# A fused eight-block transformer kernel on 8 cores: the routing arithmetic of its expert stages rewritten, and TensorE's lead in two of them changed

## The chip, the cores and the metric

The kernel runs on all 8 cores of one Trainium2 chip. Each core works on its own share: a batch entry's 256 tokens, of which it keeps 128 in the end; the cores exchange nothing. The metric is the time on the device, in microseconds (us), of the slowest core. In the profile the engines are PE (TensorE, with its weight loads as PEld), DVE (VectorE), ACT (ScalarE), POOL (GpSimd) and SP (SyncE, which here only issues transfers).

## What is computed

Eight blocks follow each other, each of the form `x = x + block(layernorm(x))`: an fp8 product, a ternary FFN, an attention over a context, **a top-2 mixture of 8 experts (moe1)**, a latent attention, **a thresholded top-8 mixture of 32 experts (moe2)**, a mixture of 4 experts chosen by token id (moe3), and a last attention with a top-2 mixture of 8 experts (moe4). The change touches the routing of moe1, moe2 and moe4. That of moe2, which is the long one, is:

```python
logits = x @ gate_weight.T                       # 256 tokens x 32 experts
probs = softmax(logits)
top_vals, top_idx = top_k(probs, 8)
renorm = top_vals / clip(sum(top_vals), 1e-12)
cum = cumsum(renorm)
num_keep = minimum(sum(cum < 0.8) + 1, 8)
rw = top_vals * (arange(8) < num_keep)
rw = rw / clip(sum(rw), 1e-12)
combine = sum(one_hot(top_idx, 32) * rw[..., None], axis=1)
# then, for every expert: out += (silu(x @ w_g.T) * (x @ w_u.T)) @ w_d.T * combine[:, e]
```

moe1 and moe4 take the two largest of 8 logits and a softmax over these two. Every expert is computed for every token and weighted, so the work does not depend on the routing's outcome.

## The kernel before

Five instruction streams are written out by hand, one for each engine, joined by semaphores; each engine runs its stream in order. Tokens lie in 2 tiles of 128 (`NT`), the 256 features in 2 slices (`KD`).

**An expert stage** works through `m["N"]` chunks of 128 hidden rows: 11 in moe1, 24 in moe2, 8 in moe3. For every chunk SP loads 128 x 768 weights into one of 8 `raw` slots; ACT rounds them (`high_gate`, `high_down`, L507 and L513); POOL subtracts the rounded part from the whole (`low_gate` L419, 128x512, and `low_down` L425, 128x256), so that TensorE can multiply in three passes. TensorE's `gate_up(c)` (L1007) is 12 matmuls into PSUM bank c % 4; ACT's `moe_silu` takes silu and the other half out to SBUF (L650, L651), then does `high_gate(n + 3)` and `high_down(n + 1)`. TensorE's `down(c)` (L1021) is 6 matmuls that add into bank 7.

**The routing** stands beside this. TensorE's `router` (L987) puts the logits in the first columns of bank 7. VectorE waits for them and runs `route_top2` (moe1, moe4) or `route_threshold` (moe2), a chain of small operations in which each waits for the one before; ACT's `route_exp` takes the exponent once. The chain ends with `normed_cw`, which leaves the weights as three bf16 parts in `cw_parts` (last instruction L1603). TensorE turns them (`turn_cw`, L839), ACT copies them to `cwT` (`turn_back_cw`, L541), TensorE spreads them over the rows of the chunks (`spread_cw`, L851), and only then does VectorE's `moe_hidden` multiply: four operations of 128x512 for every pair of chunks (L1683, L1686, L1691, L1693), the third of which waits until the pair two earlier has been used by `down`.

**The lead.** TensorE runs `LEAD[name]` chunks of `gate_up` before it turns the weights, and stays as many chunks ahead of `down` from there on:

```python
for c in range(1, LEAD[name]):
    gate_up(c)
turn_cw(name)
for i in range(3):
    spread_cw(name, i)
pe.matmul(ps[:, 7, :], ones16[:, :], zero16[0:1, :], ...)
for c in range(m["N"]):
    if 2 <= c and c % 2 == 0 and c // 2 + 2 < pairs(name):
        spread_cw(name, c // 2 + 2)
    if c + LEAD[name] < m["N"]:
        gate_up(c + LEAD[name])
    down(c)
```

ACT does `turn_back_cw` when it comes to chunk `LEAD[name]` in `moe_silu`. Between stages TensorE runs idle products (L822) on zeros.

## Time and profile before

| | us |
|---|---|
| median of 3 runs | 350.09 |
| lowest and highest run | 349.59, 350.82 |
| the profiled execution | 349.88 |
| its span, slowest core (core 0) | 348.1 |
| spans of the 8 cores | 343.0 to 348.1 |

| engine | busy us | share of the span |
|---|---|---|
| PE | 289.8 | 83% |
| PEld | 227.6 | 65% |
| DVE | 218.6 | 63% |
| ACT | 174.9 | 50% |
| POOL | 143.3 | 41% |

The span runs from a core's first to its last instruction; what lies between 348.1 and 349.88 us is outside it. The shares are means over stages of quite different kinds. The stages of core 0 lie, roughly, at 60 to 90 us (moe1), 173 to 241 us (moe2), 246 to 265 us (moe3) and 305 to 346 us (moe4).

### The profile page before, as it was taken

Reading aid. Unit: us, or ns where it says so; the run is one execution under the profiler, and the core shown is the slowest. Engines: PE = TensorE matmul, PEld = TensorE weight load, DVE = VectorE, ACT = ScalarE, POOL = GpSimd, SP = SyncE. Lnnn points to the kernel's source line nnn. Section 1 sums busy time; section 2 is a strip of 40 time slices with the busy share of each in tenths; the row PEclk is TensorE's granted clock in tenths of the full one; section 3 lists DMA queues with packets and bytes.
Section 4 is the critical chain, followed back from the end, with each engine's and each line's share of the span. In section 5 each row is a group of like instructions: output and inputs, shape, how many; then the busy total and the mean of one; then the engine's idle time right before and its main releaser. Section 6 shows DMA issues by size and latency. Waiting matters only on the chain.

```text
span 348.1 us, 5250 instructions; the slowest of 8 cores (343.0 to 348.1 us)
## 1 busy us (share of the span) xinstructions
PE 289.8 (83%) x1827; PEld 227.6 (65%) x1834; DVE 218.6 (63%) x497; ACT 174.9 (50%) x427; POOL 143.3 (41%) x139
## 2 busy tenths in 40 slices
PE   1296797889879785999795999998698897899997
PEld 0133554879558564676495799995595675478885
DVE  4799648377667979263589766657567596353121
ACT  1677464854124274354686266640642556176742
POOL 2010004676103525000559488870452810049980
PEclk9999989999998898599989699999989999999999
DMA  7999800369600000000116346438008100277500
GB/s 154 252 311 324 278 8 0 95 173 276 199 2 0 0 2 1 1 2 1 45 47 198 120 134 176 130 94 300 0 2 285 78 1 2 89 275 257 195 0 17
DMA packets 13565, 39.37 MB, mean 113 GB/s; under 512 B 2603, under 2 KB 4139, under 8 KB 13323
## 3 DMA queue, kind: packets, MB, share of 16 engines
q1 hardware_dynamic: 13539, 39.04, 36.4%
q8 instruction: 15, 0.25, 0.3%
q14 instruction: 11, 0.09, 0.1%
HBM read 38.90 MB, written 0.13 MB: 112 GB/s over the span
## 4 chain that ended last, share of the span: by engine, by line
PE 49%; DVE 22%; ACT 4%; issue 4%; POOL 4%; DVEq 0%; ACTq 0%; POOLq 0%
PE ps L1007 11%; PE ps L1021 8%; PE ps L1258 6%; PE ps L1274 4%; PE ps L1098 2%; DVE big L1775 2%; PE ps L1143 2%; POOL rounded L419 2%; PE ps L1132 2%; PE ps L1182 2%; PE ps L851 2%; DVE mxq L1761 1%; PE ps L1117 1%; DVE big L1726 1%; DVE rounded L1691 1%
## 5 line engine op out<-in xcount | busy, mean ns | idle before, releaser
L419 POOL TENSOR_TENSOR rounded<-raw,rounded 128x512 fp32r<-128x512 f32 (+1 forms) x43 | 50.8, 1184 | 56.0 <-ACT rounded L507 56.0
L1007 PE MATMUL ps<-x_hi,rounded 128*128 128x256 f32 x312 | 54.5, 299 | 2.2 <-POOL rounded L419 1.7
L1007 PEld LDWEIGHTS ps<-x_hi,rounded 128*128 128x128 f32 x312 | 45.5, 203 | 4.4 <-issue 2.7
L413 POOL TENSOR_TENSOR rstd<-rtmp,neghalf 128x2 f32<-128x2 f32 (+1 forms) x10 | 7.4, 738 | 95.9 <-DVE rtmp L1314 72.4
L1021 PE MATMUL ps<-rounded 128*128 128x256 f32 x258 | 39.2, 294 | 4.3 <-DVE rounded L1691 4.3
L1021 PEld LDWEIGHTS ps<-rounded 128*128 128x128 f32 x258 | 34.8, 197 | 6.2 <-issue 3.3
L650 ACT ACTIVATE big<-ps 128x256 f32<-128x256 f32 x43 | 16.6, 386 | 35.0 <-PE ps L1007 34.8
L425 POOL TENSOR_TENSOR rounded<-raw,rounded 128x256 fp32r<-128x256 f32 x43 | 31.7, 737 | 3.5 <-ACT rounded L513 3.5
L1007 PE MATMUL ps<-x_lo,rounded 128*128 128x256 f32 x156 | 32.7, 293 | 0.0
L822 PE MATMUL ps<-zero,ident 128*128 128x512 bf16 x113 | 27.6, 397 | 0.5 <-issue 0.2
L1007 PEld LDWEIGHTS ps<-x_lo,rounded 128*128 128x128 f32 x156 | 25.5, 200 | 0.1
L507 ACT CAST rounded<-raw 128x512 fp32r<-128x512 f32 (+1 forms) x43 | 25.1, 594 | 0.0
L1683 DVE TENSOR_TENSOR ps<-ps,big 128x512 f32<-128x512 f32 (+1 forms) x22 | 15.0, 680 | 15.5 <-PE ps L851 9.4
L1691 DVE CAST rounded<-ps 128x512 fp32r<-128x512 f32 (+1 forms) x22 | 15.0, 680 | 15.2 <-PE ps L1021 14.8
L697 ACT ACTIVATE big<-ps,nmx 128x256 f32<-128x256 f32 x32 | 14.8, 476 | 18.6 <-DVE nmx L1764 18.5
L489 POOL TENSOR_TENSOR rounded<-big,rounded 128x1024 fp32r<-128x1024 f32 x10 | 23.4, 2371 | 1.4 <-ACT rounded L731 1.4
L1903 DVE SCALAR_TENSOR_TENSOR small<-ps,cw,small 128x256 f32<-128x256 f32 x16 | 7.8, 485 | 25.8 <-ACT small L796 25.8
L1098 PE MATMUL ps<-KT_hi,rounded 128*128 128x256 f32 x64 | 18.1, 346 | 5.6 <-POOL rounded L474 2.9
L1258 PE MATMUL ps<-rounded,x_hi 128*128 128x512 f32 x64 | 22.2, 431 | 0.0
L822 PEld LDWEIGHTS ps<-zero,ident 128*128 128x128 bf16 x120 | 11.8, 102 | 13.8 <-issue 2.0
L530 ACT COPY x_res<-ps 128x256 f32<-128x256 f32 x11 | 3.6, 375 | 29.5 <-DVE xn L1332 26.2
L513 ACT CAST rounded<-raw 128x256 fp32r<-128x256 f32 x43 | 18.1, 420 | 0.0
(311 smaller groups left out, 652.2 us busy)
## 6 DMA issues: line engine op xcount, KB each, us to landing
raw<-in_moe_w SPq DMA_DIRECT2D x35, 384.0 KB, 3.9
big<-in_moe_w SPq DMA_DIRECT2D x10, 768.0 KB, 7.3
raw<-in_moe_w SPq DMA_DIRECT2D x6, 768.0 KB, 7.1
big<-in_Wo SPq DMA_DIRECT2D x1, 2048.0 KB, 15.9
raw<-in_moe_w SPq DMA_DIRECT2D x8, 256.0 KB, 3.0
big<-in_WuqT SPq DMA_DIRECT2D x1, 768.0 KB, 12.4
big<-in_w1T SPq DMA_DIRECT2D x1, 704.0 KB, 7.9
big<-in_w3T SPq DMA_DIRECT2D x1, 704.0 KB, 10.2
```

What stands on the lines that cost most here:

```text
L419: G.tensor_tensor(gate_lo[n % GATE_SLOTS][:, 0:width], raw[:, n % RAW, 0:width], gate_hi[n % GATE_SLOTS][:, 0:width].bitcast(F32), ALU.sub ...
L425: G.tensor_tensor(down_lo[n % DOWN_SLOTS], raw[:, n % RAW, gate_width(n):chunk_width(n)], down_hi[n % DOWN_SLOTS].bitcast(F32), ALU.subtra ...
L489: G.tensor_tensor(gu4_lo[u % SPLIT4], unit_parts(u)[0], gu4_hi[u % SPLIT4].bitcast(F32), ALU.subtract).then_inc(sem("gu4_split"), 1)
L507: A.copy(gate_hi[n % GATE_SLOTS][:, 0:width], raw[:, n % RAW, 0:width]).then_inc(sem("gate_hi_made"), 1)
L513: A.copy(down_hi[n % DOWN_SLOTS], raw[:, n % RAW, gate_width(n):chunk_width(n)]).then_inc(sem("down_hi_made"), 1)
L650: A.activation(kept_sg[:, c % KEPT, :], ps[:, bank, 0:T], ACT.Silu)
L822: pe.matmul(ps[:, bank, :], ident16[:, :], zero16[:, :], start=True, stop=True)
L1007: ins = pe.matmul(ps[:, c % GU_BANKS, j * T:(j + 1) * T], w[j][:, k, :], v[:, k, :], start=(i == 0), stop=(i == len(passes) - 1))
L1021: ins = pe.matmul(ps[:, 7, t * D:(t + 1) * D], h[i % 2][:, at:at + P], w, start=False, stop=False, skip_group_check=True)
L1098: pe.matmul(o, q[:, (2 * g + h // 2) % 4, h % 2, tt * P:(tt + 1) * P], k[:, :], start=(j == 0), stop=False)
L1258: ins = pe.matmul(ps[:, u % SLOT_BANKS4, :], v[:, k, 0:P], w[u % SPLIT4][:, k, :], start=(i == 0), stop=(i == len(passes) - 1))
L1691: V.tensor_copy(h_hi[i % 2][:, 0:some * T], prod).then_inc(sem("h_hi_ready"), 1)
```

## The change

It does four things.

1. **Where small tensors lie.** `inv_ps`, `prob_ps`, `rest_ps`, `renorm_ps`, `sums_ps` and `out_ps` are columns 64 to 291 of PSUM bank 7, which the logits and, later, `down` use too. They take the place of SBUF tensors (`rt2`, `cum8`, `act8`, `cw_rest`, and `prob` as the exponent's output in moe1 and moe4).
2. **The cumulative sum** of 8 values in moe2, seven additions one after another, is one scan over 16 values; `going_on` holds zeros where a token tile starts anew.
3. **Fewer operations.** The maximum with 1e-12 is gone in both places, the comparison and the multiplication in `picked` and `normed_cw` are one operation, and five operations that make `pick` are two. `route_threshold` gets two memsets of `going_on` ahead of the logits and one of `out_ps` after `shifted`.
4. **The lead**: 4 chunks rather than 5 in moe1, 6 rather than 8 in moe2; moe3 keeps 3.

```diff
--- before.py
+++ after.py
@@ -70,7 +70,7 @@
 CB_BANKS = (4, 5, 6)
 Y_FROM = 5
 SHARE_FROM = 4
-LEAD = {"moe1": 5, "moe2": 8, "moe3": 3}
+LEAD = {"moe1": 4, "moe2": 6, "moe3": 3}
 LOADED_FIRST = RAW + 6
 
 E4, F4 = 8, 512
@@ -242,7 +242,6 @@
         owner = sb("owner", [P, 32], BF16)
         owners1 = sb("owners1", [P, MOES["moe1"]["E"], REST1], BF16)
         cw_parts = sb("cw_parts", [P, NT, P], BF16)
-        cw_rest = sb("cw_rest", [P, NT, 32])
         cwT, cwT3 = sb("cwT", [P, T], BF16), sb("cwT3", [P, T], BF16)
 
 
@@ -260,8 +259,12 @@
         valid = sb("valid", [P, 1])
         mx1, es1, rs1 = (sb(n, [P, NT]) for n in ("mx1", "es1", "rs1"))
         logit, left = (sb(n, [P, NT, 48]) for n in ("logit", "left"))
-        top, pick, act8, cum8 = (sb(n, [P, NT, 8]) for n in ("top", "pick", "act8", "cum8"))
-        rt, rt2 = sb("rt", [P, NT]), sb("rt2", [P, NT])
+        top, pick = (sb(n, [P, NT, 8]) for n in ("top", "pick"))
+        rt = sb("rt", [P, NT])
+        prob_ps, rest_ps = (ps[:, 7, at:at + 64].rearrange("p (t e) -> p t e", t=NT) for at in (64, 128))
+        renorm_ps, sums_ps, out_ps = (ps[:, 7, at:at + NT * 8].rearrange("p (t e) -> p t e", t=NT) for at in (192, 224, 256))
+        going_on = sb("going_on", [P, NT * 8])
+        inv_ps = ps[:, 7, 288:288 + NT]
         prob, cw = sb("prob", [P, NT, 32]), sb("cw", [P, NT, 32])
         router1, router2, router4 = sb("router1", [P, KD, 8]), sb("router2", [P, KD, 32]), sb("router4", [P, KD, E4])
         tok, seg = sb("tok", [P, NT], I32), sb("seg", [P, NT], I32)
@@ -634,7 +637,7 @@
 
             def route_exp(name, E_, n=NT):
                 act.wait_ge(sem("shifted"), ROUTED[name] + 1)
-                A.activation(prob[:, 0:n, 0:E_], prob[:, 0:n, 0:E_], ACT.Exp).then_inc(sem("exp_ready"), 1)
+                A.activation((prob if name == "moe2" else prob_ps)[:, 0:n, 0:E_], prob[:, 0:n, 0:E_], ACT.Exp).then_inc(sem("exp_ready"), 1)
 
             def moe_silu(name, stop=CHUNKS):
 
@@ -1574,25 +1577,22 @@
                 for t in range(n):
                     ch.do(V.match_replace(left[:, t, 0:width], pick[:, t, :], logit[:, t, 0:width], miss))
                 ch.sync()
-                ch.do(V.tensor_tensor(cw[:, 0:n, 0:E_], left[:, 0:n, 0:E_], logit[:, 0:n, 0:E_], ALU.not_equal))
-                ch.sync()
-
-            def normed_cw(name, E_, n):
-
-                ch.do(V.tensor_tensor(cw[:, 0:n, 0:E_], cw[:, 0:n, 0:E_], prob[:, 0:n, 0:E_], ALU.mult))
+
+            def normed_cw(name, E_, miss, n):
+
+                ch.do(V.scalar_tensor_tensor(cw[:, 0:n, 0:E_], left[:, 0:n, 0:E_], miss, prob_ps[:, 0:n, 0:E_],
+                                             ALU.is_equal, ALU.mult))
                 ch.sync()
                 ch.do(V.tensor_reduce(rt[:, 0:n], cw[:, 0:n, 0:E_], AX.X, ALU.add))
                 ch.sync()
-                ch.do(V.tensor_scalar(rt[:, 0:n], rt[:, 0:n], 1e-12, None, ALU.max))
-                ch.sync()
-                ch.do(V.reciprocal(rt[:, 0:n], rt[:, 0:n]))
-                ch.sync()
-                spread_rt = rt[:, 0:n].unsqueeze(2).to_broadcast([P, n, E_])
+                ch.do(V.reciprocal(inv_ps[:, 0:n], rt[:, 0:n]))
+                ch.sync()
+                spread_rt = inv_ps[:, 0:n].unsqueeze(2).to_broadcast([P, n, E_])
                 if name not in MOES:
                     V.tensor_tensor(cw[:, 0:n, 0:E_], cw[:, 0:n, 0:E_], spread_rt, ALU.mult).then_inc(sem("cw_ready"), 1)
                     dve.wait_ge(sem("cw_ready"), WEIGHED[name] + 1)
                     return
-                rest = cw_rest[:, 0:n, 0:E_]
+                rest = rest_ps[:, 0:n, 0:E_]
                 ch.do(V.tensor_tensor(rest, cw[:, 0:n, 0:E_], spread_rt, ALU.mult))
                 ch.do(V.tensor_tensor(cw_part(0, E_, n), cw[:, 0:n, 0:E_], spread_rt, ALU.mult))
                 ch.sync()
@@ -1619,57 +1619,53 @@
                     ch.do(V.max(top[:, t, :], logit[:, t, 0:E_]))
                 ch.sync()
                 ch.do(V.tensor_copy(pick[:, 0:n, 0:2], top[:, 0:n, 0:2]))
-                V.tensor_tensor(prob[:, 0:n, 0:E_], logit[:, 0:n, 0:E_], top[:, 0:n, 0:1].to_broadcast([P, n, E_]),
-                                ALU.subtract).then_inc(sem("shifted"), 1)
+                V.tensor_tensor(prob[:, 0:n, 0:E_], lg, top[:, 0:n, 0:1].to_broadcast([P, n, E_]), ALU.subtract
+                                ).then_inc(sem("shifted"), 1)
                 ch.sync()
                 picked(E_, E_ + 6, -BIG, n)
                 dve.wait_ge(sem("exp_ready"), ROUTED[name] + 1)
-                normed_cw(name, E_, n)
+                normed_cw(name, E_, -BIG, n)
 
             def route_threshold(name):
 
                 E_ = 32
                 ch.do(V.memset(logit[:, :, E_:E_ + 8], 2.0))
+                ch.do(V.memset(going_on[:, :], 1.0))
+                ch.sync()
+                ch.do(V.memset(going_on[:, :].rearrange("p (t e) -> p t e", t=NT)[:, :, 0:1], 0.0))
                 lg = logits_in_bank(name, E_, NT)
                 ch.do(V.tensor_reduce(rt[:, :], lg, AX.X, ALU.max))
                 ch.sync()
                 V.tensor_tensor(prob[:, :, :], lg, rt[:, :].unsqueeze(2).to_broadcast([P, NT, E_]), ALU.subtract
                                 ).then_inc(sem("shifted"), 1)
+                ch.do(V.memset(out_ps[:, :, 0:1], 0.0))
                 dve.wait_ge(sem("exp_ready"), ROUTED[name] + 1)
                 ch.do(V.tensor_reduce(rt[:, :], prob[:, :, :], AX.X, ALU.add))
                 ch.sync()
-                ch.do(V.reciprocal(rt2[:, :], rt[:, :]))
-                ch.sync()
-                ch.do(V.tensor_tensor(logit[:, :, 0:E_], prob[:, :, :], rt2[:, :].unsqueeze(2).to_broadcast([P, NT, E_]),
-                                      ALU.mult))
+                ch.do(V.reciprocal(inv_ps, rt[:, :]))
+                ch.sync()
+                spread_rt = inv_ps.unsqueeze(2).to_broadcast([P, NT, E_])
+                ch.do(V.tensor_tensor(logit[:, :, 0:E_], prob[:, :, :], spread_rt, ALU.mult))
+                ch.do(V.tensor_tensor(prob_ps, prob[:, :, :], spread_rt, ALU.mult))
                 ch.sync()
                 for t in range(NT):
                     ch.do(V.max(top[:, t, :], logit[:, t, 0:E_]))
-                ch.do(V.tensor_copy(prob[:, :, :], logit[:, :, 0:E_]))
                 ch.sync()
                 ch.do(V.tensor_reduce(rt[:, :], top[:, :, :], AX.X, ALU.add))
                 ch.sync()
-                ch.do(V.tensor_scalar(rt[:, :], rt[:, :], 1e-12, None, ALU.max))
-                ch.sync()
-                ch.do(V.reciprocal(rt2[:, :], rt[:, :]))
-                ch.sync()
-                ch.do(V.tensor_tensor(cum8[:, :, :], top[:, :, :], rt2[:, :].unsqueeze(2).to_broadcast([P, NT, 8]), ALU.mult))
-                ch.sync()
-                for j in range(1, 8):
-                    ch.do(V.tensor_tensor(cum8[:, :, j:j + 1], cum8[:, :, j:j + 1], cum8[:, :, j - 1:j], ALU.add))
-                    ch.sync()
-
-                ch.do(V.memset(act8[:, :, 0:1], 1.0))
-                ch.do(V.tensor_scalar(act8[:, :, 1:8], cum8[:, :, 0:7], 0.8, None, ALU.is_lt))
-                ch.sync()
-                ch.do(V.tensor_tensor(pick[:, :, :], top[:, :, :], act8[:, :, :], ALU.mult))
-                ch.sync()
-                ch.do(V.tensor_scalar(act8[:, :, :], act8[:, :, :], -2.0, 2.0, ALU.mult, ALU.add))
-                ch.sync()
-                ch.do(V.tensor_tensor(pick[:, :, :], pick[:, :, :], act8[:, :, :], ALU.add))
+                ch.do(V.reciprocal(inv_ps, rt[:, :]))
+                ch.sync()
+                ch.do(V.tensor_tensor(renorm_ps, top[:, :, :], inv_ps.unsqueeze(2).to_broadcast([P, NT, 8]), ALU.mult))
+                ch.sync()
+                ch.do(V.tensor_tensor_scan(sums_ps.rearrange("p t e -> p (t e)"), going_on[:, :],
+                                           renorm_ps.rearrange("p t e -> p (t e)"), 0.0, ALU.mult, ALU.add))
+                ch.sync()
+                ch.do(V.tensor_scalar(out_ps[:, :, 1:8], sums_ps[:, :, 0:7], 0.8, 2.0, ALU.is_ge, ALU.mult))
+                ch.sync()
+                ch.do(V.tensor_tensor(pick[:, :, :], out_ps, top[:, :, :], ALU.max))
                 ch.sync()
                 picked(E_, E_ + 8, -1.0, NT)
-                normed_cw(name, E_, NT)
+                normed_cw(name, E_, -1.0, NT)
 
             def moe_hidden(name):
```

VectorE, routing of moe2, from behind the sum of the eight largest probabilities to the first weighted one. Names: `cum` is `cum8`, `act` is `act8`, `ps` is PSUM. Before:

```order
L1652 TENSOR_SCALAR rt<-rt 128x2
L1654 RECIPROCAL rt<-rt 128x2
L1656 TENSOR_TENSOR cum<-top,rt 128x16
L1659 TENSOR_TENSOR cum<-cum 128x2 x7
L1662 MEMSET act 128x2
L1663 TENSOR_SCALAR act<-cum 128x2x7
L1665 TENSOR_TENSOR pick<-top,act 128x16
L1667 TENSOR_SCALAR act<-act 128x16
L1669 TENSOR_TENSOR pick<-pick,act 128x16
L1575 MATCH_REPLACE left<-pick,logit 128x40 x2
L1577 TENSOR_TENSOR cw<-left,logit 128x64
L1582 TENSOR_TENSOR cw<-cw,prob 128x64
```

VectorE, the same piece, after:

```order
L1656 RECIPROCAL ps<-rt 128x2
L1658 TENSOR_TENSOR ps<-top,ps 128x16
L1660 SCALAR_TENSOR_TENSOR ps<-going_on,ps 128x16
L1663 TENSOR_SCALAR ps<-ps 128x2x7
L1665 TENSOR_TENSOR pick<-ps,top 128x16
L1578 MATCH_REPLACE left<-pick,logit 128x40 x2
L1583 SCALAR_TENSOR_TENSOR cw<-left,ps 128x64
```

Twelve rows, of which one stands for seven additions, have become seven; the seven additions, the two around `act` and `pick` and the comparison with `logit` are gone, and nearly every row has `ps` on one side.

TensorE, the end of moe2, from the last `gate_up` on. Before, with L1007 `gate_up`, L1021 `down`, L851 `spread_cw` and L822 the idle products of the next stage:

```order
L1007 MATMUL ps<-x_hi,rounded 128x256 x4
L1007 MATMUL ps<-x_lo,rounded 128x256 x2
L1007 MATMUL ps<-x_hi,rounded 128x256 x4
L1007 MATMUL ps<-x_lo,rounded 128x256 x2
L1021 MATMUL ps<-rounded 128x256 x6
L851 MATMUL ps<-cwT,absorbed 128x256 x2
L1021 MATMUL ps<-rounded 128x256 x12
L851 MATMUL ps<-cwT,absorbed 128x256 x2
L1021 MATMUL ps<-rounded 128x256 x36
L822 MATMUL ps<-zero,ident 128x512 x16
```

TensorE, the same place, after (three lines further down in the file):

```order
L1010 MATMUL ps<-x_hi,rounded 128x256 x4
L1010 MATMUL ps<-x_lo,rounded 128x256 x2
L1010 MATMUL ps<-x_hi,rounded 128x256 x4
L1010 MATMUL ps<-x_lo,rounded 128x256 x2
L1024 MATMUL ps<-rounded 128x256 x6
L854 MATMUL ps<-cwT,absorbed 128x256 x2
L1024 MATMUL ps<-rounded 128x256 x36
L825 MATMUL ps<-zero,ident 128x512 x16
```

Before, eight chunks of `down` followed the pair of the last `gate_up` and its `down` with two spreads among them (12, then 36 matmuls); now six do (36), behind one spread. The other two have moved into the loop, where a `gate_up` stands before each. In the same way two chunks of `gate_up` have moved from ahead of `turn_cw` to behind it.

## Rows read from the trace of the kernel before

**Rows 1.** Spans: core, us from its first to its last instruction, mean granted clock.

```profile
core 0: 348.1 us, clock 0.951
...
core 2: 343.0 us, clock 0.960
```

**Rows 2.** The chain that ended last, in time: start us, us, what.

```profile
177.71 1.23 DVE cum L1659
...
190.90 0.69 DVE cw_parts L1603
```

**Rows 3.** VectorE in time, core 0: start us, us, line, operation, tiles, [idle <-releaser].

```profile
174.43 0.22 DVE L1636 TENSOR_TENSOR prob<-ps,rt 128x64 f32<-128x64 f32 x1
174.97 0.22 DVE L1639 TENSOR_REDUCE rt<-prob 128x2 f32<-128x64 f32 x1 [0.32 <-ACT prob L637]
...
176.31 0.17 DVE L1652 TENSOR_SCALAR rt<-rt 128x2 f32<-128x2 f32 x1
...
176.92 2.92 DVE L1659 TENSOR_TENSOR cum<-cum 128x2 f32<-128x2 f32 x7
...
183.85 0.09 DVE L1575 MATCH_VALUE_LOAD left<-pick,logit 128x8 f32 x1
...
184.32 0.81 DVE L1577 TENSOR_TENSOR cw<-left,logit 128x64 f32<-128x64 f32 x1
...
186.10 0.90 DVE L1586 TENSOR_SCALAR rt<-rt 128x2 f32<-128x2 f32 x1
187.03 0.17 DVE L1588 RECIPROCAL rt<-rt 128x2 f32<-128x2 f32 x1
...
198.73 0.69 DVE L1683 TENSOR_TENSOR ps<-ps,big 128x512 f32<-128x512 f32 x1
```

**Rows 4.** GpSimd in time, core 0, same columns.

```profile
177.63 1.29 POOL L419 TENSOR_TENSOR rounded<-raw,rounded 128x512 fp32r<-128x512 f32 x1 [6.78 <-ACT rounded L507]
```

**Rows 5.** TensorE in time, core 0, second expert stage.

```profile
183.24 0.71 PE L1007 MATMUL ps<-x_hi,rounded 128*128 128x256 f32 x4 [0.28 <-POOL rounded L419]
...
191.64 0.39 PE L839 MATMUL ps<-ident,cw_parts 128*128 128x128 bf16 x2 [2.87 <-DVE cw_parts L1603]
192.49 1.46 PE L851 MATMUL ps<-cwT,absorbed 128*128 128x256 bf16 x6 [0.46 <-ACT cwT L541]
...
200.61 0.39 PE L851 MATMUL ps<-cwT,absorbed 128*128 128x256 bf16 x2
...
232.59 1.68 PE L1021 MATMUL ps<-rounded 128*128 128x256 f32 x12
...
241.04 3.40 PE L822 MATMUL ps<-zero,ident 128*128 128x512 bf16 x15
```

**Rows 6.** VectorE in time, core 0, end of the second expert stage.

```profile
235.50 0.69 DVE L1691 CAST rounded<-ps 128x512 fp32r<-128x512 f32 x1
...
238.29 0.69 DVE L1691 CAST rounded<-ps 128x512 fp32r<-128x512 f32 x1
```

**Rows 7.** TensorE in time, core 0, first expert stage.

```profile
65.88 0.74 PE L1007 MATMUL ps<-x_hi,rounded 128*128 128x256 f32 x4 [0.58 <-POOL rounded L419]
...
67.91 0.71 PE L1007 MATMUL ps<-x_hi,rounded 128*128 128x256 f32 x4 [0.33 <-POOL rounded L419]
...
71.42 0.83 PE L851 MATMUL ps<-cwT,owner 128*128 128x256 bf16 x6 [1.71 <-ACT cwT L541]
...
77.28 0.39 PE L851 MATMUL ps<-cwT,owner 128*128 128x256 bf16 x2
```

**Rows 8.** TensorE in time, core 2, second expert stage.

```profile
188.60 0.83 PE L851 MATMUL ps<-cwT,absorbed 128*128 128x256 bf16 x6 [1.70 <-ACT cwT L541]
...
195.58 0.39 PE L851 MATMUL ps<-cwT,absorbed 128*128 128x256 bf16 x2
```

**Rows 9.** Windows, core 0: busy (instructions) by engine, PEclk, DMA share, GB/s.

```profile
191.60:198.40 6.80, 6.30 (x27) 4.94 (x28) 5.06 (x8) 1.39 (x4) 1.81 (x2) 0.51 0.45 142
```

**Rows 10.** VectorE in time, core 0, last expert stage.

```profile
308.08 0.48 DVE L1903 SCALAR_TENSOR_TENSOR small<-ps,cw,small 128x256 f32<-128x256 f32 x1 [0.69 <-ACT small L796]
```

## The prediction, made before the changed kernel had run

> **What bounds the kernel now.** First the spans: core 0 ends last at 348.1 us, and core 2 is 5.1 us shorter, on the same program [rows 1]. Then the chain that ended last. It runs on TensorE through the expert stages, but from about 177 to 192 us it runs over VectorE's routing of moe2 [rows 2]. So I read VectorE there in order of time. Up to 176.5 us a step costs what its size asks: 0.22 us for 64 elements, 0.17 for 16 or fewer, with 0.03 to 0.04 between two of them [rows 3]. From 177.63 us POOL is at its subtractions of 1.29 us, one behind another [rows 4], and steps of the same size swell: seven additions of 2 elements take 2.92 us together, a comparison 0.81, a maximum over 2 elements 0.90. Not all swell. The reciprocal at 187.03 is at 0.17, and the value load at 183.85 at 0.09, with POOL busy [rows 3]. What swells has both inputs in SBUF, or is a one-input copy or scalar operation from SBUF to SBUF; it waits for POOL to come between two subtractions. The whole routing, from 174.97 to 191.58 us, is 16.6 us.
>
> What it costs shows on TensorE. `gate_up` of chunk 5 starts at 183.24, held up by POOL's split. After chunk 7 TensorE is idle for 2.87 us until the weights are there, turns them at 191.64, and spreads them from 192.49 [rows 5]. The granted clock from 191.6 to 198.4 us is 0.51, the 1.2 GHz level, after that idle time [rows 9]. I use the next spread, at 200.61, as a mark: from it on TensorE never waits until 232.59 [rows 5].
>
> **The routing of moe2.** New steps behind the exponent: 64-wide are the sum, the two products with the reciprocal, the weighted comparison, its sum, the first part and the rest, the second part, and the differences; 16 elements or fewer have three reciprocals, the sum of the top, its scaling, the scan, the scalar step and the maximum. That is 8 x 0.26 + 8 x 0.21 = 3.8 us, with 0.2 for the two products that start right behind another, 0.4 for the two top-8 searches, and 0.47 for the two replacements (183.85 to 184.32) [rows 3]: 4.9 us. The two added memsets of `going_on` stand between the split of x and the logits; two small steps are at most 0.4, and I take 0.1, as they are memsets of 16 and 2 elements that read nothing. The one of `out_ps` is under ACT's exponent. So the weights are ready at 174.97 + 0.1 + 4.9 = 180.0 us instead of 191.58.
>
> The trace shows no scan. As bounds I take 0.17 (2 elements) and 2.92 (what it replaces) [rows 3], and I choose 0.2, because 16 elements are nearer to the first and only one input is in SBUF. Operands in PSUM, with 64 elements, are in the trace at 0.22, the same as from SBUF (174.43 and 174.97) [rows 3]; with POOL at work only ones of 128x512 are, such as the product at 198.73, with one input from PSUM and one from SBUF, at 0.69, just as a rounding of that size out of PSUM takes with POOL idle [rows 3, 6]. So per step I bound PSUM's price between nothing and the 0.73 more that the maximum paid. Either end leaves the sum below as it is, by the cover that follows.
>
> **The lead of 6.** TensorE reaches `turn_cw` after chunk 5. That chunk starts at 183.24 whatever the routing does, since POOL paces it. What follows is ACT: it takes silu, rounds two tiles, and only then turns the weights back. Moe1 shows this order with the weights there in time: 67.91 to 71.42, 3.51 us from the last `gate_up` to the spread, of which 1.71 are idle for ACT [rows 7]. So the spread comes at 183.24 + 3.51 = 186.75 us. ACT could spread for weights that come as late as 185.8 (before, 191.58 to 192.49 took 0.9). The routing thus has 5.8 us of cover, and half of its 11.6 us gain is worth nothing.
>
> From spread to mark takes 5.86 us at a full clock (71.42 to 77.28) [rows 7], 8.12 at the low one (192.49 to 200.61) [rows 5], 6.98 on core 2, whose weights came in time but whose clock fell behind the spread (188.60 to 195.58) [rows 8]. I take the middle one: TensorE still stands idle for 1.7 us there, and of slow cores it takes one to set the time. Mark at 186.75 + 6.98 = 193.73, **6.88 us earlier**.
>
> From the mark, 16 loop passes remain instead of 14. A pass takes (232.59 - 200.61) / 14 = 2.28 us: **+4.57**. The tail shrinks. Before, eight `down` took 232.59 to 241.04, more than their matmuls, because VectorE makes h for a pair in 2.79 us (235.50 to 238.29), only two pairs deep [rows 5, 6]. One pair fewer is **-2.79**. Together moe2 ends 6.88 - 4.57 + 2.79 = 5.1 us earlier.
>
> **Moe1.** POOL is idle while its routing runs, nothing swells, and the spread waits for ACT, not for VectorE [rows 7]: fewer steps are worth nothing. The lead is worth a little. Chunk 4 came 2.03 us behind chunk 3, paced by POOL [rows 7], where a `gate_up` needs 1.44 (a pass of 2.28 is 12 + 6 matmuls and on average one spread, 0.12 each, and `gate_up` is 12 of them). With four ahead, chunk 4 comes behind the spread and no longer waits: -0.6. The tail has a `gate_up` more as cover: 0.
>
> **Moe4.** Two VectorE steps fewer, some 0.4 us; but VectorE waits 0.69 for ACT's silu behind it [rows 10]. 0. If that cover went, 0.4.
>
> **Sum.** 348.1 - 5.1 - 0.6 = 342.4 us of span. With the 1.8 outside it (349.88 - 348.1) 344.2, and with the 0.2 by which the median (350.09) is above the profiled execution **344.4 us**. Nothing is given back later, I think: core 2 reached its mark 5.03 us before core 0 (195.58, 200.61) and ended 5.1 before it [rows 1, 5, 8].
>
> **The rivals.** *The clock stays up* on every slow core, as on core 0 in moe1: the mark is 1.12 us earlier, 343.3. *The clock stays down* for as long as before on the core that ends last: 1.14 later, 345.5. For both speaks one trace each; against the first, that eight cores must all be spared. [...]
>
> *The PSUM columns don't free the steps.* If the seven steps that fall behind 177.63, from the weighted comparison on, still swelled by 0.73 each, the weights would come at 180.0 + 5.1 = 185.1, still covered: the same 344.4. A false mechanism would hide behind a right time. The Trainium skill, in "SBUF — State Buffer" (section Who interferes with whom), says that a VectorE instruction with one SBUF input, outside the two-port modes, does not contend with GpSimd; by that rule the weights are there at 180.0, and this rival falls.
>
> *Slower: the routing gets no shorter.* One unknown operation, the scan, or PSUM's access, costs 11.6 us more, or 0.77 on each of 15 steps. Then the spread is at 192.49 as before, with two chunks fewer done: +4.57 - 2.79 - 0.6 = +1.2, 351.3 us. It decides from 5.8 + 5.7 = 11.5 us too much, beyond which nothing is gained. Against it: small PSUM operands at 0.22.
>
> *Given back later.* TensorE comes to moe4 earlier, and its weights, whose loads wait for earlier buffers, do not. Half of the gain lost would be 347.3, all of it 350.1. Core 2 speaks against it, though there only one core was early, and all share the memory.
>
> **Chances.** The forecast 0.50 (with the PSUM rival inside it at 0.05); clock up 0.20; clock down 0.15; half given back 0.07; all given back or nothing won 0.04; slower 0.04. The range takes in the first three with half a microsecond for the scan, the moe1 term and the spread of runs: 342.6 to 346.2. A measurement here can tell about 0.3%, 1.05 us, from no change: faster 0.92, same 0.04, slower 0.04.
>
> **What would show it.** In the profile after: no step of the moe2 routing above 0.3 us with POOL busy, the scan among them; its last step near 180 us (as seen from a router at 173); no wait of `turn_cw` for VectorE; a wait of 1.7 us of the spread for ACT; passes of 2.28 us; a tail of 5.7 us. A swollen step denies the mechanism, a `turn_cw` that waits the cover, and a new wait in moe4 the last claim.

## The result, and the profile after

| | before | after |
|---|---|---|
| median of the runs, us | 350.16 | 344.75 |
| lowest and highest | 349.59, 350.82 | 344.59, 345.61 |
| profiled execution, its slowest core | 349.88, core 0 | 344.83, core 3 |
| its span | 348.1 | 343.0 |
| TensorE, VectorE busy on that core | 83%, 63% | 84%, 60% |

The ratio is 0.985, with a 95% interval of 0.983 to 0.987. Forecast were 344.4 us, in a range of 342.6 to 346.2. A few executions, whatever the version, have TensorE's clock down for long stretches on several cores; ratios leave them out, and where one was profiled (the lead alone, below) only its cores 2 and 3 are read.

The spans, as in [rows 1]. Core 3 sets the time now, and core 0, which did before, ends 3.8 us sooner than core 3:

```profile
core 0: 339.2 us, clock 0.955
...
core 3: 343.0 us, clock 0.945
...
core 7: 342.7 us, clock 0.945
```

The chain of work that ended last, on core 3, where [rows 2] were (start, us, what):

```profile
182.31 0.70 POOL rounded L428
183.00 1.26 POOL rounded L422
...
184.40 1.68 PE ps L1010 x12
...
187.57 0.28 ACT cwT L544
...
187.90 0.83 PE ps L854 x6
```

VectorE's routing has left the chain: it goes from POOL's split through the last `gate_up` and ACT's copies to the spread. VectorE in time on core 0 beside [rows 3], and POOL beside [rows 4] (line numbers ahead of the routing have grown by 3):

```profile
171.64 0.07 DVE L1633 MEMSET going_on<- 128x16 f32 x1
...
172.59 0.22 DVE L1643 TENSOR_REDUCE rt<-prob 128x2 f32<-128x64 f32 x1 [0.26 <-ACT prob L640]
...
174.40 0.20 DVE L1660 TENSOR_TENSOR_SCAN ps<-going_on,ps 128x16 f32<-128x16 f32 x1
...
175.52 0.22 DVE L1583 SCALAR_TENSOR_TENSOR cw<-left,ps 128x64 f32<-128x64 f32 x1
...
176.62 0.23 DVE L1599 TENSOR_TENSOR ps<-ps,cw_parts 128x64 f32<-128x64 f32 x1
...
177.15 0.22 DVE L1603 TENSOR_TENSOR cw_parts<-ps,cw_parts 128x64 bf16<-128x64 f32 x1
```

```profile
175.11 1.28 POOL L422 TENSOR_TENSOR rounded<-raw,rounded 128x512 fp32r<-128x512 f32 x1 [6.65 <-ACT rounded L510]
```

From 172.59 to the end of the last step at 177.37 the routing takes 4.78 us instead of 16.6, and 4.78 on each of the other cores too. The scan takes 0.20, no step more than 0.29, and those from 175.52 on ran beside POOL. TensorE on core 0 beside [rows 5, 6]:

```profile
180.86 0.71 PE L1010 MATMUL ps<-x_hi,rounded 128*128 128x256 f32 x4 [0.27 <-POOL rounded L422]
...
182.36 0.28 PE L842 MATMUL ps<-ident,cw_parts 128*128 128x128 bf16 x2
...
184.36 0.83 PE L854 MATMUL ps<-cwT,absorbed 128*128 128x256 bf16 x6 [1.71 <-ACT cwT L544]
...
191.34 0.39 PE L854 MATMUL ps<-cwT,absorbed 128*128 128x256 bf16 x2
...
231.59 1.85 PE L1024 MATMUL ps<-rounded 128*128 128x256 f32 x12 [0.62 <-DVE rounded L1687]
...
233.51 2.75 PE L825 MATMUL ps<-zero,ident 128*128 128x512 bf16 x12
```

The turn no longer waits for VectorE; the spread waits 1.71 us for ACT, and the mark is 6.98 behind it. To see where the 5.1 us of span came from, I cut the slowest core of either profile at the same places of TensorE's stream (the first `router` product and the first idle product behind each stage; us):

| stretch | before, core 0 | after, core 3 | difference |
|---|---|---|---|
| start to moe1's router | 59.86 | 59.16 | -0.70 |
| moe1 | 30.62 | 31.59 | +0.97 |
| to moe2's router | 82.57 | 82.01 | -0.56 |
| moe2 | 67.99 | 62.96 | -5.03 |
| to moe4's router | 63.70 | 63.91 | +0.21 |
| moe4, to the last addition | 40.80 | 40.82 | +0.02 |

Moe2 brought 5.0 us where 5.1 were forecast, moe1 lost 1 where 0.6 were to be won, and moe4 neither gained nor gave back. Below, "behind the router" counts from that first product of moe2.

### The profile page after: what moved, and what is told of

Its sections match the earlier page's. It is cut to its first block, busy times and chain, and to the rows that moved or that the text cites. A ratio compares the mean times of both kernels' runs of the same rounds, so it can differ in the third digit from the quotient of the medians.

```text
span 343.0 us, 5244 instructions; the slowest of 8 cores (337.3 to 343.0 us)
## 1 busy us (share of the span) xinstructions
PE 289.3 (84%) x1834; PEld 230.3 (67%) x1834; DVE 204.5 (60%) x484; ACT 175.0 (51%) x427; POOL 143.5 (42%) x139
## 4 chain that ended last, share of the span: by engine, by line
PE 56%; DVE 15%; ACT 4%; POOL 4%; issue 3%; DVEq 0%; ACTq 0%; POOLq 0%
PE ps L1010 15%; PE ps L1024 8%; PE ps L1261 7%; PE ps L1277 4%; PE ps L1101 3%; PE ps L1185 2%; DVE big L1771 2%; POOL rounded L422 2%; PE ps L1135 2%; PE ps L1146 2%; PE ps L1173 2%; PE ps L854 2%; DVE mxq L1757 1%; PE ps L1120 1%; DVE big L1722 1%
## 5 line engine op out<-in xcount | busy, mean ns | idle before, releaser
L1010 PE MATMUL ps<-x_hi,rounded 128*128 128x256 f32 x312 | 55.9, 305 | 0.7 <-ACT x_hi L539 0.5
L1010 PEld LDWEIGHTS ps<-x_hi,rounded 128*128 128x128 f32 x312 | 47.0, 209 | 2.0 <-issue 1.1
L653 ACT ACTIVATE big<-ps 128x256 f32<-128x256 f32 x43 | 16.6, 385 | 36.2 <-PE ps L1010 36.0
L1010 PE MATMUL ps<-x_lo,rounded 128*128 128x256 f32 x156 | 33.7, 300 | 0.0
L1679 DVE TENSOR_TENSOR ps<-ps,big 128x512 f32<-128x512 f32 (+1 forms) x22 | 15.0, 681 | 25.1 <-PE ps L854 15.1
L825 PE MATMUL ps<-zero,ident 128*128 128x512 bf16 x120 | 29.7, 401 | 0.0
L1010 PEld LDWEIGHTS ps<-x_lo,rounded 128*128 128x128 f32 x156 | 26.7, 209 | 0.1
L1687 DVE CAST rounded<-ps 128x512 fp32r<-128x512 f32 (+1 forms) x22 | 14.9, 680 | 13.4 <-PE ps L1024 13.0
L1101 PE MATMUL ps<-KT_hi,rounded 128*128 128x256 f32 x64 | 19.3, 363 | 4.1 <-DVE rounded L1736 2.7
L1101 PEld LDWEIGHTS ps<-KT_hi,rounded 128*128 128x128 f32 x64 | 14.4, 225 | 5.7 <-issue 5.6
L1757 DVE TENSOR_REDUCE mxq<-ps 128x4 f32<-128x1024 f32 x8 | 9.8, 1225 | 13.8 <-PE ps L1103 13.7
```

Of the source, the lines that this page charges most:

```text
L653: A.activation(kept_sg[:, c % KEPT, :], ps[:, bank, 0:T], ACT.Silu)
L825: pe.matmul(ps[:, bank, :], ident16[:, :], zero16[:, :], start=True, stop=True)
L1010: ins = pe.matmul(ps[:, c % GU_BANKS, j * T:(j + 1) * T], w[j][:, k, :], v[:, k, :], start=(i == 0), stop=(i == len(passes) - 1))
L1101: pe.matmul(o, q[:, (2 * g + h // 2) % 4, h % 2, tt * P:(tt + 1) * P], k[:, :], start=(j == 0), stop=False)
L1679: V.tensor_tensor(prod, prod, kept_sg[:, kept, :].rearrange("p c t -> p (c t)"), ALU.mult).then_inc(sem("v_made"), 1)
L1687: V.tensor_copy(h_hi[i % 2][:, 0:some * T], prod).then_inc(sem("h_hi_ready"), 1)
```

## The experiments

**One part alone.** The first run has the new lead in the old kernel, the second the new routing with the old lead.

```diff
-LEAD = {"moe1": 5, "moe2": 8, "moe3": 3}
+LEAD = {"moe1": 4, "moe2": 6, "moe3": 3}
```

> The kernel before with the lead alone changed, 4 chunks in moe1 and 6 in moe2; the routing is the old one. Theory (the lead pays only if the weights come early): the moe2 routing still takes some 16.6 us from its first sum, TensorE turns the weights as late as before (some 18 us behind the router) but with two chunks fewer done, so moe2 is 4.6 - 2.8 = 1.8 us longer from router to its end, moe1 0.6 shorter: about 351.3 us, ratio 1.003. Rival (the lead brings most of the gain by itself, through the shorter tail): 347 us or less. The wait of the turning matmul for VectorE should grow from 2.9 to some 6.7 us.

Measured: 349.23 us, ratio 0.997 (0.995 to 1.000). No loss, and a small gain at most. VectorE, then TensorE, on core 3:

```profile
171.52 2.81 DVE L1659 TENSOR_TENSOR cum<-cum 128x2 f32<-128x2 f32 x7
...
184.22 0.22 DVE L1603 TENSOR_TENSOR cw_parts<-cw_rest,cw_parts 128x64 bf16<-128x64 f32 x1
```

```profile
184.50 0.39 PE L839 MATMUL ps<-ident,cw_parts 128*128 128x128 bf16 x2 [4.99 <-DVE cw_parts L1603]
185.36 1.46 PE L851 MATMUL ps<-cwT,absorbed 128*128 128x256 bf16 x6 [0.46 <-ACT cwT L541]
```

On this core TensorE waits 4.99 us instead of 2.85, where 6.7 were expected. But the weights come earlier too: the routing, from its first sum to its last step, takes 14.9 us instead of 16.6. POOL has two chunks fewer to split ahead of the spread and is done when the last step runs (0.22 us, before 0.68 on this core), and earlier steps fell more kindly between its subtractions. The spread is 17.7 us behind the router instead of 19.34 on that core, and the mark 7.46 behind it instead of 8.27. With +1.76 from the mark to the end, the stage is 0.7 us shorter, not 1.8 longer. On core 2 the routing takes 13.6 us as before, TensorE waits 2.87 us where it had not waited, and the stage is as long as before (66.2 us).

```diff
-LEAD = {"moe1": 4, "moe2": 6, "moe3": 3}
+LEAD = {"moe1": 5, "moe2": 8, "moe3": 3}
```

> The changed kernel with the old leads, 5 and 8. Theory: the weights are ready some 7 us behind the router, and TensorE gets to them only after chunk 7, whose start POOL paces; the spread waits 1.7 us for ScalarE, some 17.6 us behind the router instead of 19.4, and the clock falls for a shorter time or not at all behind it: moe2 is 3 to 4.5 us shorter than before, 346.0 to 347.3 us, ratio 0.989 to 0.992. Rival (the shorter routing is worth the whole gain and the lead nothing): 344.8 us.

Measured: 346.77 us, ratio 0.991 (0.989 to 0.994). The new routing alone is worth 3.6 us, the lead alone 1.2 (its interval reaches no change), and both together 5.4. TensorE on core 0:

```profile
187.70 0.28 PE L842 MATMUL ps<-ident,cw_parts 128*128 128x128 bf16 x2
189.69 0.83 PE L854 MATMUL ps<-cwT,absorbed 128*128 128x256 bf16 x6 [1.71 <-ACT cwT L544]
```

On none of the eight cores has the turn a wait for VectorE with a lead of 8 either; it simply comes two chunks later. The clock fell behind the spread on all eight, for a shorter time than before (6.97 to 6.98 us to the mark, before 8.12 on core 0). Eight ahead were a cover for a slow routing, and they hold back a fast one.

**What made the routing short.** The small tensors back in SBUF, all else as in the changed kernel (the same for `renorm_ps`, `sums_ps`, `out_ps` and `inv_ps`):

```diff
-        prob_ps, rest_ps = (ps[:, 7, at:at + 64].rearrange("p (t e) -> p t e", t=NT) for at in (64, 128))
+        prob_ps, rest_ps = (sb(n, [P, NT, 32])[:, :, :] for n in ("prob_ps", "rest_ps"))
```

> The changed kernel with its small tensors (inv_ps, prob_ps, rest_ps, renorm_ps, sums_ps, out_ps) in SBUF instead of PSUM; the scan, the fewer operations and the leads of 4 and 6 stay. Theory (VectorE waits for a port that POOL holds, and PSUM operands avoid it): the steps up to POOL's first subtraction are short, those behind it that have two SBUF inputs, or are copies in SBUF, swell to 0.5 to 1.3 us again; the weights come some 12 to 13 us behind the router instead of 7, just covered by the six chunks, so the time is within 0.5% of the changed kernel's 344.75. Rival (the swelling came from the many dependent steps, not from where the tensors lie): no step above 0.3 us, weights 7 us behind the router. Rival (PSUM is needed for the time): 346 us or more.

Measured: 345.2 us, ratio 0.986 (0.982 to 0.989), not to be told from the changed kernel. VectorE on core 0:

```profile
177.38 0.19 DVE L1660 TENSOR_TENSOR_SCAN sums_ps<-going_on,renorm_ps 128x16 f32<-128x16 f32 x1
...
178.49 1.17 DVE L1583 SCALAR_TENSOR_TENSOR cw<-left,prob_ps 128x64 f32<-128x64 f32 x1
179.69 0.22 DVE L1586 TENSOR_REDUCE rt<-cw 128x2 f32<-128x64 f32 x1
...
180.54 1.32 DVE L1599 TENSOR_TENSOR rest_ps<-rest_ps,cw_parts 128x64 f32<-128x64 f32 x1
181.89 0.63 DVE L1601 CAST cw_parts<-rest_ps 128x64 bf16<-128x64 f32 x1
182.56 1.25 DVE L1603 TENSOR_TENSOR cw_parts<-rest_ps,cw_parts 128x64 bf16<-128x64 f32 x1
```

The routing takes 8.22 us (175.59 to 183.81), against 4.78 with PSUM and 16.6 before. Taken in this order, 8.4 us of the 11.8 come from the scan and the fewer operations, and 3.4 from PSUM. I had given PSUM more: the weights were to come 12 to 13 us behind the router, and they were there at 9.5 to 10.1. A short chain gets its first half done before POOL begins, and only four steps are left to swell. Which ones do is as read in [rows 3]: two inputs from SBUF 1.17 to 1.32, a copy from SBUF to SBUF 0.63, a reduction 0.22. The two products behind the reciprocal, also with two SBUF inputs, fell in a pause of POOL and are at 0.22 and 0.23.

**What swells them.** In the old kernel, POOL's subtractions of moe2, from the fourth gate chunk and the second down chunk on, write zeros instead and read nothing. The products with the low parts of those weights thus add nothing:

```diff
+                if MOES["moe2"]["first"] + GATE_SLOTS <= n < MOES["moe3"]["first"]:
+                    G.memset(gate_lo[n % GATE_SLOTS][:, 0:width].bitcast(F32), 0.0).then_inc(sem("gate_split"), 1)
+                    return
```

> The kernel before, where POOL in moe2 fills the low parts of all chunks but the first three with zeros (a memset, which reads nothing) in place of the subtraction; the small products with the low parts are thus zero. Theory (the swollen steps wait for the read side of a port that POOL's subtraction holds): the operations with two SBUF inputs go back to 0.2 us, and the weights come 7 to 9 us behind the router instead of 18; copies and scalar steps from SBUF to SBUF may still swell if they wait for the write side too. Rival (the steps are slow for another reason than POOL's reads, such as any POOL activity): they stay at 0.5 to 1.3 us. The time says little, as the memset's own duration differs from the subtraction's.

Measured: 343.36 us, ratio 0.981 (0.976 to 0.985). VectorE and POOL on core 3:

```profile
177.28 1.35 DVE L1665 TENSOR_TENSOR cum<-cum 128x2 f32<-128x2 f32 x7
...
180.23 0.22 DVE L1588 TENSOR_TENSOR cw<-cw,prob 128x64 f32<-128x64 f32 x1
...
181.89 0.32 DVE L1607 CAST cw_parts<-cw_rest 128x64 bf16<-128x64 f32 x1
```

```profile
178.01 0.53 POOL L420 MEMSET rounded<- 128x512 f32 x1 [6.80 <-ACT rounded L513]
```

All of the old operations are there, POOL writes as many elements, and every two-input step is at its size's 0.17 to 0.23, also those that ran while a memset did (180.23, beside POOL's from 180.20 to 180.73). The routing takes 7.1 us. So the swelling hangs on POOL's subtractions, which read two tiles from SBUF, and not on its writing; only the copy, at 0.32, and a scalar step on two elements, at 0.26, are still a little longer. That POOL needs 0.53 instead of 1.29 us also takes its pacing off TensorE, so the time here says nothing on the routing alone.

**How much the routing may cost.** In the changed kernel, the last reciprocal of moe2's routing is done 21 times, and in another version 46 times, each waiting for the one before:

```diff
+                for _ in range(21 if name == "moe2" else 1):
-                ch.do(V.reciprocal(inv_ps[:, 0:n], rt[:, 0:n]))
-                ch.sync()
+                    ch.do(V.reciprocal(inv_ps[:, 0:n], rt[:, 0:n]))
+                    ch.sync()
```

> The changed kernel, with the reciprocal in normed_cw of moe2 done 21 times instead of once, each waiting for the one before: 20 steps of 0.17 us with 0.04 between them, about 4.2 us more on the routing's path. Theory of the cover: in the changed kernel TensorE turns the weights 11.3 to 13.2 us behind its router, when POOL and ACT have brought chunk 5, and the weights are there 6.5 to 7.2 us behind it; with 4.2 us more they are there at 10.7 to 11.4, so nothing changes: 344.4 to 345.2 us, turn and spread where they were. Rival (the routing's length still counts one for one): 4.2 us more, 349 us. Rival (every routing step delays ACT or POOL a little through the memory that they share): some tenths of a us, 345.2 to 345.8.

Measured: 345.26 us, ratio 0.987 (0.984 to 0.989). The weights come 4.2 us later, and moe2 takes 62.6 to 63.2 us on all cores, as without them (62.84 to 63.05 on seven of eight). TensorE on core 0 still turns without a wait for VectorE:

```profile
185.74 0.28 PE L842 MATMUL ps<-ident,cw_parts 128*128 128x128 bf16 x2
187.74 0.83 PE L854 MATMUL ps<-cwT,absorbed 128*128 128x256 bf16 x6 [1.71 <-ACT cwT L544]
```

> The same with 45 added reciprocals, about 9.5 us more: the weights are there 16.0 to 16.7 us behind the router. Theory of the cover: TensorE now waits for VectorE at the turn (at 11.3 to 13.2 us without it), and the spread comes 0.9 us behind the weights, 17 to 17.6 us behind the router, instead of 13.3 to 15.1: some 2.5 to 4 us later, with the clock down behind the wait as before the change (1.1 us more on some cores): 347.5 to 349.5 us. Rival (nothing but the lead made the gain): no change, 344.8 us. Rival (one for one): 354 us.

Measured: 349.08 us, ratio 0.997 (0.995 to 0.999). TensorE on core 0:

```profile
183.34 0.39 PE L842 MATMUL ps<-ident,cw_parts 128*128 128x128 bf16 x2 [4.28 <-DVE cw_parts L1604]
184.19 1.46 PE L854 MATMUL ps<-cwT,absorbed 128*128 128x256 bf16 x6 [0.47 <-ACT cwT L544]
```

9.4 us more in the routing move the spread from 13.7 to 17.0 us behind the router on core 0: the cover is 9.4 - 3.3 = 6.1 us. The clock falls during this wait and the mark is 7.8 us behind it instead of 7.0, another 0.8. The stage is 3.9 us longer on that core, and 3.7 on core 3, where the clock came up late without the added steps and early with them; the median rose by 4.3. Between cores whose clock comes up late in both, the spread moves from 15.1 to 17.5, a cover of 7.0 us.

**The lead, and the clock behind the spread.** Moe1 at its old lead of 5, moe2 at 6:

```diff
-LEAD = {"moe1": 4, "moe2": 6, "moe3": 3}
+LEAD = {"moe1": 5, "moe2": 6, "moe3": 3}
```

> The changed kernel with moe1's lead back at 5, moe2's at 6. In the changed kernel's profile TensorE's clock fell behind the first spread of moe1 on 4 of 8 cores (6.97 us from spread to the next one, instead of 5.86), with the lead of 5 on 1 of 24 cores in three profiles. Theory (the lead of 4 wins 0.6 us by its arithmetic and loses 1.1 on the cores whose clock falls, and the slowest core is one of these): 5.86 us on 7 or 8 cores, moe1 some 30.5 us from router to end on all, time 344.2 to 345.0, no measurable difference to the changed kernel's 344.75. Rival (the 0.6 us of the prediction are a net gain): 345.4 us.

Measured: 344.39 us, ratio 0.983 (0.980 to 0.985), as expected not to be told from the changed kernel. What the lead of 4 does in moe1 stands on TensorE of the changed kernel, on core 1 and on core 3:

```profile
68.64 0.83 PE L854 MATMUL ps<-cwT,owner 128*128 128x256 bf16 x6 [1.71 <-ACT cwT L544]
...
69.72 0.74 PE L1010 MATMUL ps<-x_hi,rounded 128*128 128x256 f32 x4
...
74.49 0.39 PE L854 MATMUL ps<-cwT,owner 128*128 128x256 bf16 x2
```

```profile
69.36 0.83 PE L854 MATMUL ps<-cwT,owner 128*128 128x256 bf16 x6 [1.71 <-ACT cwT L544]
...
70.44 1.06 PE L1010 MATMUL ps<-x_hi,rounded 128*128 128x256 f32 x4
...
76.34 0.39 PE L854 MATMUL ps<-cwT,owner 128*128 128x256 bf16 x2
```

The wait and the work are the same, but on core 3 four matmuls take 1.06 us instead of 0.74 and the mark is 6.98 behind the spread instead of 5.85: the clock has fallen to its lower level. Moe1 then takes 31.6 us; with the clock up, 29.8 to 30.5; before, 30.4 to 30.8 on seven cores. The clock fell on 4 of 8 cores with a lead of 4; with 5 on 1 of 8 both before and in this run, and on none in the second run. It isn't by chance on which. Earlier in the stage, ahead of any of this, the clock of core 3 had been down once already, and that of core 1 had not (same columns as in [rows 9]; core 3, then core 1):

```profile
60.60:63.60 3.00, 3.00 (x16) 3.00 (x16) 2.05 (x16) 2.37 (x5) 0.34 (x1) 0.50 0.41 118
```

```profile
60.60:63.60 3.00, 3.00 (x27) 3.00 (x27) 2.00 (x15) 2.54 (x6) 0.30 (x1) 1.00 0.39 129
```

The profiles of five versions with a lead of 4 in moe1 and the full wait (the changed kernel, the third run, the two with the longer routing, and the next) have 40 cores. On 17 the clock had been down shortly behind the router, with the turn 8.2 us behind it, and on 16 of these it fell again behind the spread. On the other 23, with the turn at 7.4 to 7.6, it never did. In moe2 with a lead of 6 (the changed kernel, the third run, the first with a longer routing and this one, 32 cores) it fell on all 13 cores whose clock had been down early for about as short a time (turn at 11.7), on none of the 5 where it had not been down (11.3), and on none of the 14 where it stayed down until 7 us behind the router (13.0 to 13.3). With other leads it goes otherwise: with 5 in moe1 it fell on 2 of 32 cores, neither of which had been down, and with 8 on all eight of the second run. What ties the second fall to the first no run shows.

> The changed kernel with a lead of 4 in moe2 as well. The weights come 7 us behind the router and chunk 3 starts some 8.5 us behind it, so they are still in time. Theory: the spread comes 3.9 us earlier (two chunks that POOL paces at 1.95), two passes more cost 4.6, and the tail is one pair of VectorE shorter, 2.8: 2.1 us less, 342.6 us, ratio to before 0.978. Rival (with four ahead the waits go into the loop: passes above 2.28 us because silu, h or POOL come late, or TensorE waits for the weights): 344.75 or more. Rival (the clock falls behind the spread on more cores): 343.7.

The lead is 4 in both stages. Measured: 344.26 us, ratio 0.984 (0.981 to 0.987), not to be told from the changed kernel; the forecast for this run, 342.6, failed. The spread comes only 3.4 us earlier on core 3, little more than two `gate_up` of 1.44, since of the chunks taken out ahead of it just one waited for POOL (0.24 us). From mark to end it takes 3.0 to 3.2 us more: two more passes are +4.57, and the tail shrinks by 1.4 us only. TensorE on core 0, the last `down`:

```profile
234.79 1.85 PE L1024 MATMUL ps<-rounded 128*128 128x256 f32 x12 [0.93 <-DVE rounded L1687]
236.48 1.69 PE L825 MATMUL ps<-zero,ident 128*128 128x512 bf16 x7
```

The last pair still waits for VectorE's h. The stage wins up to 0.6 us, and the lead of 6 had already taken most of what there was.

The next version gives TensorE work during ACT's turn-back: seven products on zeros into bank 5, which nobody reads there, in moe1 and moe2.

```diff
     turn_cw(name)
+    for _ in range(7):
+        pe.matmul(ps[:, 5, :], ident16[:, :], zero16[:, :], start=True, stop=True)
```

> The changed kernel with 7 products of zeros into the idle bank 5 between turning the weights and spreading them, in moe1 and moe2, some 1.5 us of the 1.7 that TensorE waits there for ScalarE. Theory (it is this idle time behind which the clock falls): 5.86 us from spread to the next one in both stages on all cores, instead of 6.97 on 4 and 2 of 8; moe1 1.1 us shorter on the cores concerned, time 343.6 to 344.2. Rival (the clock falls for what came before, POOL's waits between the chunks): the same 6.97 on several cores, 344.75. Rival (the products delay the spread): spread more than 2.0 us behind the turn, and slower.

Measured: 343.42 us, ratio 0.980 (0.977 to 0.982), the lowest median of a kernel that computes everything, 1.3 us below the changed kernel. TensorE on core 0:

```profile
184.94 1.67 PE L1037 MATMUL ps<-zero,ident 128*128 128x512 bf16 x7
186.81 0.83 PE L854 MATMUL ps<-cwT,absorbed 128*128 128x256 bf16 x6 [0.20 <-ACT cwT L544]
...
192.67 0.39 PE L854 MATMUL ps<-cwT,absorbed 128*128 128x256 bf16 x2
```

The spread is 1.99 us behind the turn, as before, and all 16 marks (8 cores, both stages) are 5.85 to 5.87 behind it, where without the products 6 of 16 were at 6.97 and 6.98. Five of the 16 are cores of the kind on which the clock had been down early and otherwise falls. The time is slightly under the expected 343.6 to 344.2. The mean span of the eight cores, as a median over all runs of a version, fell from 340.2 us to 339.6; the slowest core gained more than the mean.

> Both: leads of 4 and 4, and the 7 products of zeros. If the two effects add: 341.5 to 342.5 us, ratio to before 0.975 to 0.978. If the clock is not the idle time's doing: as with the leads of 4 and 4 alone.

The same with a lead of 4 in both stages. Measured: 344.77 us, ratio 0.984 (0.981 to 0.987), against an expected 341.5 to 342.5: the forecast failed. All 16 marks are at 5.86 again and moe2 takes 60.3 to 63.0 us, but the time of the slowest core has not followed.

The last run adds idle products ahead of moe2. In all versions TensorE waits 1.86 us there for VectorE's xn, and on five cores of the changed kernel the clock stays low well into the first chunks. Their turn is then 13.1 to 13.2 us behind the router, not 11.3 to 11.7.

```diff
-"moe2": (3, 16)
+"moe2": (3, 24)
```

> The version with seven zero products between the turn and the spread (343.4 us), and with 24 idle products instead of 16 ahead of moe2's tokens. In all versions TensorE waits 1.86 us for VectorE's xn behind the 16, and on five of eight cores the granted clock then stays low over the first chunks of moe2, whose turn comes 13.1 to 13.2 us behind the router instead of 11.3 to 11.7. If that wait is what lets the clock fall, eight more products (0.23 us each at a full clock, 1.8 us) fill it, the turn is 11.3 to 11.7 us behind the router on all cores, and the slowest core gains up to 1.4 us: 342.0 to 342.8 us. Rival (the clock falls at the f32 turns and router products of little width, or by chance): the times behind the router stay mixed, 343.4 us. Rival (the added products delay the turn of the tokens on a core with a low clock): 343.5 to 344.5 us.

Measured: 344.01 us, ratio 0.982 (0.980 to 0.985). The expected 342.0 to 342.8 were missed, though the stage did what the theory said. TensorE on core 0:

```profile
167.49 0.66 PE L818 MATMUL ps<-ident,xn 128*128 128x128 f32 x4 [0.15 <-DVE xn L1337]
...
179.88 0.28 PE L842 MATMUL ps<-ident,cw_parts 128*128 128x128 bf16 x2
```

On all eight cores the turn is 11.3 us behind the router, and moe2 takes 61.1 to 61.3 us instead of 61.5 to 63.3: up to 2.0 us shorter, 1.5 on average. The products didn't delay the turn of the tokens, which still comes as soon as xn is there, so the rival that has them do so falls. The mean span of the eight cores in this profile is 337.8 us, against 340.5 with the seven products alone; as a median over all runs of either version it is 338.3 against 339.6. But the slowest core of this profile, at 342.2, is 4.4 longer than the mean. It came to moe1's router at 61.36 us, 1.9 later than the mean of the eight (others at 57.8 to 60.7), and took 2.0 more than the mean from moe1 to moe2's router. The windows from 50 to 60 us show one place where it lost time, on core 5 and on core 1 (busy by engine, PEclk, DMA share, GB/s):

```profile
50.00:60.00 10.00, 9.94 (x44) 5.79 (x41) 7.46 (x23) 4.85 (x13) 2.15 (x3) 0.70 0.00 0
```

```profile
50.00:60.00 10.00, 8.10 (x51) 5.31 (x50) 8.43 (x33) 4.12 (x12) 5.07 (x5) 0.97 0.01 2
```

The clock of core 5 was 0.70 there, long before the expert stages. The metric is the slowest of eight cores, each of which loses some microseconds at places like this in one run and not in the next. So what was won in moe2 shows in the mean of the cores, by 1.2 us, and not in the median of the time. Whether this version is better or worse than the one with seven products stays open; their intervals overlap.

## Why the prediction was right, and where its steps weren't

**The bound** was read rightly: the end of the routing set the spread of moe2, and that routing is gone from the chain.

**The routing: 4.9 us, weights at 180.0.** It took 4.78. The scan, which no trace had shown, took the 0.2 chosen, for which there had been no more than an argument between bounds of 0.17 and 2.92. Small steps with PSUM operands cost 0.17 to 0.23, the same as from SBUF. The memsets of `going_on` were under the wait for the logits and cost nothing rather than 0.1. The rival "the PSUM columns don't free the steps" falls: beside POOL they took 0.17 to 0.23, and the third run shows what they swell by without PSUM. Yet it would have changed nothing in the time, as was said: the third run's kernel is as fast. (That rival counted seven steps; there are eight, which would have brought the weights to 185.8, the very end of the cover.) The Trainium skill, in "SBUF — State Buffer" (Who interferes with whom), has a VectorE instruction with at most one SBUF input free of GpSimd, and one with two contend with a GpSimd instruction that reads SBUF but not with one that only writes it. The traces agree: with one SBUF input the product at 176.62 took 0.23, with two 1.32 in the third run, and in the fourth, beside memsets, 0.22.

**The cover: 5.8 us.** The two runs with a longer routing give 6.1 on core 0, 7.0 on cores whose clock comes up late, and nothing lost for the first 4.2 us. Half of the routing's gain was indeed worth nothing.

**The spread at 186.75, that is 13.70 us behind the router.** On core 0 it came 13.69 behind. On five of the eight cores, though, and among them those that now end last, it came 15.1 to 15.2 behind. The step that failed is "that chunk starts at 183.24 whatever the routing does, since POOL paces it": it was read on one core, whose clock came up early. On core 3 TensorE, not POOL, was late in the first chunks, and POOL's splits came late behind it:

```profile
174.70:176.70 2.00, 2.00 (x11) 2.00 (x11) 1.53 (x11) 1.54 (x2) 0.00 (x0) 0.50 0.00 0
```

In this window of the changed kernel the clock is at 0.50, the 1.2 GHz level. Before, only core 2 had so long a low stretch, and it cost nothing there: POOL began later for it, the routing took 13.6 us instead of 16.6, and core 2 had the shortest moe2 of all (66.2 us).

**Spread to mark: 6.98.** On the two cores whose turn came at 11.7 us the clock fell, and it was 6.97 and 6.98; on the other six 5.85 to 5.87, core 3 among them. The rival "the clock stays up" described what happened on the slowest cores, but not with its 343.3: there the spread was 1.4 us later and the mark 1.1 us sooner behind it. Two errors nearly cancelled, and moe2 fell by 4.8 to 5.1 us on cores 0, 3 and 7, the ones that set the times. The Trainium skill, in "TensorE: Matmul & The Clock Gate" (HAM oscillation), describes a kernel in which every burst starts at half rate, behind waits for data that are longer than this one. Here a wait of 1.71 us was enough in 6 of 16 cases.

**Passes +4.57, tail -2.79.** From mark to end it took 41.96 us on core 3, before 40.20 there: +1.76 for a forecast 1.78. The last `down` take 5.4 us on core 3 and 5.7 on core 0, forecast 5.7.

**Moe1: -0.6.** This is the mis-sized term. With the clock up it was -0.4 to -0.8; with the clock down +1.0 to +1.2 on three cores, core 3 among them, and +0.1 on core 7, where it had been down before too. I had priced the falling clock for moe2 alone, though the same wait stands in moe1.

**Moe4 and what is given back: 0.** From the router to the last addition 40.80 and 40.82 us. No new wait appeared, and the rival "given back later" falls.

**The slower rival** falls, as the routing did get shorter. Its price was wrong too: the first run, which has the old routing and the new lead, took 349.23 us and not 351.3. It held the routing's end fixed, while with fewer chunks POOL's work was taken from beside it and the routing took 14.9 us on core 3.

From slowest core to slowest core it was thus -5.0 in moe2 and +1.0 in moe1, where -5.1 and -0.6 were forecast. The 0.7 and 0.6 us by which the stretches ahead of moe1 and moe2 were shorter, which the change doesn't touch, and 0.2 more ahead of moe4 brought the span to 343.0, against 342.4 forecast: the agreement owes something to chance.

## What to carry to other kernels

A lead that covers a slow step is a cost once that step is fast: 3.6 us from the routing alone became 5.4 with the lead set again. Before pricing a gain by a paced step, look at it on every core: what a long wait hid, a low clock at the start of the stage here, is the next thing late. And where a chain of small VectorE steps lies beside another engine's streaming of SBUF, first make it short enough to be done ahead of that, then move operands.

## What the hardware showed that I hadn't expected

A wait of 1.71 us of TensorE, always the same, brought its clock down on some cores and not on others, at 1.1 us each, and mostly on those whose clock had been down early in the same stage. With a lead of 4 in either stage, or 6 in moe2, it fell on 32 of the 33 cores that had had one short low stretch there, and on none of the others. Filled with seven products on zeros (0.20 us left), it didn't fall once in the 48 cases of three kernels, 14 of which had had that stretch. The 1.86 us ahead of moe2, cut to 0.15, likewise: the turn came 11.3 us behind the router on eight cores of eight, before at 11.3 to 13.2.

VectorE's steps with two SBUF inputs took 1.17 to 1.32 us instead of 0.22 beside POOL's subtractions, about as long as one of them (1.29), and 0.22 beside POOL's memsets of the same tiles.
